# Moving the tensors that hold M by 32 bytes in a graph-attention kernel

## The chip, the cores and the metric

One core of a Trainium2 chip runs the kernel. The metric is the device time of one execution in microseconds (us). Three executions of the kernel before took 839.54, 839.82 and 840.02 us; the median is 839.82 us.

## What is computed

For each of 128 graphs of 128 nodes with 512 features, in float32:

```python
output = einsum('bni,io->bno', x, weight)
q = einsum('bni,io->bno', x, wq)
k = einsum('bni,io->bno', x, wk)
alpha = einsum('bno,bmo->bnm', q, k)
alpha = maximum(alpha, 0.0) * (adj != 0)
alpha = softmax(alpha, axis=1)
x = layernorm(x + einsum('bnm,bmo->bno', alpha, output))
```

Since alpha is x (wq wk^T) x^T, the kernel computes M from wq and wk once and then uses only M, of 512 by 512.

## The kernel before

The graphs are handled two at a time: 64 pairs, one pair to a half of the code, four halves to a round. For each pair TensorE (PE) computes Y, which is x times M (y_product, L324), then in one go V = x times weight and alpha from x and Y (v_product, L329), and last the product of the softmax with V (attend, L524). Y and V are computed by a scheme of seven block products instead of eight, named A11, A12, A22, S1, S2, S3 and S4; sums and differences of blocks are made by ScalarE (ACT), VectorE (DVE) and GpSimd (POOL).

Numbers are split into a high and a low part of type float32r, in tensors whose names end in _hi and _lo. Each block product (product, L315) is six matmuls: for two chunks of the contraction, high by high, high by low and low by high. The first operand of a matmul, the left one, is the one loaded as weights, 128 by 128, by a load of its own ahead of the matmul; the right one streams by (moving). So y_product has blocks of m_hi and m_lo as weights and 256 columns of xo_hi and xo_lo moving. v_product has blocks of xo_hi and xo_lo as weights and moves 384 columns of wy_hi and wy_lo (products A11, A12, A22 and S1) or 256 columns of wr_hi and wr_lo (products S2, S3 and S4). A trace row names the moving operand first and the weights second, as in `xo_hi,m_hi`.

In a half of the loop PE's order is written out by hand (half, L435): v A11, y A11, v S2, y S2, v S1, y S1, v S3, y S3, v A12, y A12, attend of the pair before, v A22, y A22, v S4, y S4. Each product waits for semaphores that tell that its operands are split and its bank is read out. The halves with both a y and a v product are those of pairs 2 to 61. Ahead of them stand the warm-up on zeros (L617), the product of wq and wk (L619), first_step (whole_y, L339, with M against 512 columns) and two first halves; behind them a tail without M (last_pairs, L552).

M is written once at the start: m_hi by ScalarE (L867, L873), m_lo by VectorE (L1261). Then PE alone reads it. minus_half holds two constants of -0.5 per partition, written by POOL (L1560) and read by one activation of ScalarE (L850) and by POOL's pow (L1529, L1648).

A tensor's address in a partition follows from the order of the sb calls (L55 on), each size padded to a multiple of 32 bytes. In the kernel before, m_hi starts at byte 16512 and m_lo at 30848, both 0 modulo 64; minus_half at 45184; wy_hi at 45216, and wy_lo, wr_hi, wr_lo, xo_hi, xo_lo, v_hi, v_lo, p_hi and p_lo all at 32 modulo 64, as are wq_hi, wq_lo, wk_hi and wk_lo. Every block that PE reads of them starts a multiple of 512 bytes behind the tensor's start.

Of the kernel before, what the change touches and what calls it, by code (L numbers as in the profile page):

```python
# [6 lines left out]
F32R = mybir.dt.float32r  # L7
# [6 lines left out]
P = 128  # L14
BANK = 512
HALF = 256
# [19 lines left out]
def graph_attention_layernorm(nc, xt, x, adjt, w, wqt, wkt, out):  # L36
# [10 lines left out]
    with ctx:  # L47
        def sb(name, shape, dt=F32, to=ctx):
            return to.enter_context(nc.sbuf_tensor(name, shape, dt))
# [2 lines left out]
            return ctx.enter_context(nc.semaphore(name))  # L52


        m_hi, m_lo = sb("m_hi", [P, 7, 2, HALF], F32R), sb("m_lo", [P, 7, 2, HALF], F32R)  # L55

        minus_half = sb("minus_half", [P, 2])
        wy_hi, wy_lo = sb("wy_hi", [P, 4, 2, BANK], F32R), sb("wy_lo", [P, 4, 2, BANK], F32R)
        wr_hi, wr_lo = sb("wr_hi", [P, 3, 2, HALF], F32R), sb("wr_lo", [P, 3, 2, HALF], F32R)
        xo_hi0, xo_lo0 = sb("xo_hi0", [P, 7, 2, HALF], F32R), sb("xo_lo0", [P, 7, 2, HALF], F32R)  # L60
# [1624 lines left out]
```

How the kernel before makes its waits and increments, by code:

```python
        @block.sync  # L229
# [4 lines left out]
            def next_raw(r, k):  # L234
                sp.wait_ge(x_lo_a[k % 2], (r * 2 + k // 2 - 1) * 2)
                sp.wait_ge(x_lo_s[k % 2], (r * 2 + k // 2 - 1) * 2)
                load_raw(r, k)
# [1 line left out]
            def half(r, k):  # L240
                q = r * 4 + k
                if there(r, k + 2):
                    if there(r, k):
                        sp.wait_ge(kept_done, q + 1)
                    sp.dma_start(adj_in[k % 2][:, :, :], adjt[q + 2, :, :, :]).then_inc(adj_loaded[k % 2], 16)
                if k % 2 == 0 and seven(r, k) and there(r, k + 5):
                    next_raw(r, k + 5)
                if there(r, k - 2):
                    sp.wait_ge(normalised, q - 1)
                    s = (k - 2) % 4
                    sp.dma_start(out_q[q - 2, :, :, :], x_in[s][:, :, :]).then_inc(stored[s], 16)
                if there(r, k + 1):
                    s = (k + 1) % 4
                    if there(r, k - 3):
                        sp.wait_ge(stored[s], (r + (k + 1) // 4) * 16)
                    elif q == 1:
                        sp.wait_ge(w_split, W_PARTS)
                        sp.wait_ge(wt_split, WT_PARTS)
                    sp.dma_start(x_in[s][:, :, :], x_q[q + 1, :, :, :]).then_inc(x_loaded[s], 16)
                if k % 2 == 0 and there(r, k) and there(r, k + 6):
                    next_raw(r, k + 6)
# [20 lines left out]
                load_raw(0, k)  # L283
            sp.wait_ge(m_split, M_PARTS)
            sp.wait_ge(x_lo_a[1], 2)
```

## Time and profile before

| | |
|---|---|
| median of three executions | 839.82 us |
| the profiled execution | 839.07 us |
| its span, first to last instruction | 837.3 us |
| TensorE matmuls (PE) | 828.3 us busy, 99%, 5815 |
| TensorE weight loads (PEld) | 805.0 us busy, 96%, 5815 |
| VectorE (DVE) | 719.7 us, 86% |
| ScalarE (ACT) | 622.7 us, 74% |
| GpSimd (POOL) | 641.3 us, 77% |
| mean granted clock of TensorE | 0.998 of 2.4 GHz |

The profile is of one execution. An engine's busy time is the union of its instructions. Matmuls are pipelined: each one's row is longer than the distance to the next one's start, so a busy PE says that it had something under way, not that it ran at its peak. The distance between two starts in the timeline is what a matmul costs in the stream.

### The profile page before, as it was taken

To read this page: it belongs to the slowest core of one execution; us is meant where nothing else is said; L and a number is where in the kernel's file an instruction comes from. 1 tells how busy PE (TensorE), PEld (TensorE's weight loads), DVE (VectorE), ACT (ScalarE), POOL (GpSimd) and SP (SyncE) were. 2 spreads that over 40 slices of the span, in tenths; PEclk is the share of its full clock that TensorE was granted. 3 is DMA by queue.
4 is the path that set the end of the run, shared out by engine and by line. 5 is a ranking of instruction groups with operands and counts; after the bars stand their busy time and mean duration, and the time that the engine had idled before them with its cause. 6 is when DMAs were issued, how large, how long until landed. Compare 5 with 4: busy or idle time off the path is not lost.

```text
span 837.3 us, 19933 instructions
## 1 busy us (share of the span) xinstructions
PE 828.3 (99%) x5815; PEld 805.0 (96%) x5815; DVE 719.7 (86%) x1811; ACT 622.7 (74%) x1634; POOL 641.3 (77%) x700
## 2 busy tenths in 40 slices
PE   9999999999999999999999999999999999999996
PEld 6999999999999999999999999999999999999995
DVE  6988888988888888888888888888889888889877
ACT  5577777777777777877777777777777777777775
POOL 2798787778778788778788788787788787788543
PEclk9999999999999999999999999999999999999999
DMA  8134443344344344343334343344343344343233
GB/s 296 47 97 154 141 139 132 124 130 153 131 145 132 113 138 157 116 159 132 113 134 160 113 162 128 117 132 163 113 157 118 132 132 151 125 154 118 89 120 127
DMA packets 55017, 112.78 MB, mean 135 GB/s; under 512 B 4304, under 2 KB 12752, under 8 KB 54992
## 3 DMA queue, kind: packets, MB, share of 16 engines
q1 hardware_dynamic: 54560, 111.69, 40.3%
q10 hardware_dynamic: 432, 0.79, 0.3%
q8 instruction: 12, 0.20, 0.1%
q14 instruction: 13, 0.11, 0.0%
HBM read 78.91 MB, written 33.55 MB: 134 GB/s over the span
## 4 chain that ended last, share of the span: by engine, by line
PE 99%; DVE 0%; POOL 0%; POOLq 0%; issue 0%; DVEq 0%; ACT 0%
PE banks L320 87%; PE banks L539 10%; PE banks L620 1%; PE banks L618 1%; DVE x_in L1392 0%; POOLq L47 0%; POOL rstd L1529 0%; PE banks L549 0%; DVE x_in L1463 0%; DVEq L47 0%; DVE v_lo L1040 0%; ACT v_hi L1026 0%; DVE zeros L1298 0%; POOL offset L1531 0%; DVE neg_mean L1444 0%
## 5 line engine op out<-in xcount | busy, mean ns | idle before, releaser
L320 PE MATMUL banks<-xo_hi,m_hi 128*128 128x256 f32 (+1 forms) x884 | 249.4, 282 | 0.0
L320 PE MATMUL banks<-xo_lo,m_hi 128*128 128x256 f32 (+1 forms) x884 | 248.9, 282 | 0.0
L320 PE MATMUL banks<-xo_hi,m_lo 128*128 128x256 f32 (+1 forms) x884 | 248.4, 281 | 0.0
L320 PE MATMUL banks<-wy_hi,xo_hi 128*128 128x384 f32 (+1 forms) x532 | 178.0, 335 | 0.0
L320 PE MATMUL banks<-wy_hi,xo_lo 128*128 128x384 f32 (+1 forms) x532 | 177.3, 333 | 0.0
L320 PE MATMUL banks<-wy_lo,xo_hi 128*128 128x384 f32 (+1 forms) x532 | 177.0, 333 | 0.0
L1470 POOL TENSOR_TENSOR xo_lo<-raw,xo_hi 128x768 fp32r<-128x768 f32 (+1 forms) x122 | 170.4, 1398 | 0.0
L320 PEld LDWEIGHTS banks<-xo_lo,m_hi 128*128 128x128 f32 x884 | 166.4, 188 | 0.8
L320 PEld LDWEIGHTS banks<-xo_hi,m_lo 128*128 128x128 f32 x884 | 166.1, 188 | 0.7
L320 PEld LDWEIGHTS banks<-xo_hi,m_hi 128*128 128x128 f32 x884 | 165.7, 187 | 1.1
L1043 DVE TENSOR_TENSOR vt<-banks,vt 128x256 f32<-128x256 f32 x305 | 127.3, 417 | 30.8 <-PE banks L320 27.9
L1043 DVE TENSOR_TENSOR yt<-banks,yt 128x256 f32<-128x256 f32 x310 | 129.5, 418 | 25.4 <-ACT yt L708 15.3
L1470 POOL TENSOR_TENSOR wy_lo<-yt,wy_hi 128x384 fp32r<-128x384 f32 (+2 forms) x93 | 101.8, 1095 | 58.5 <-ACT wy_hi L723 32.8
L1529 POOL TENSOR_TENSOR rstd<-var_eps,minus_half 128x2 f32<-128x2 f32 x63 | 45.3, 719 | 91.6 <-DVE var_eps L1183 88.2
L1040 DVE TENSOR_TENSOR xo_lo<-raw,xo_hi 128x256 fp32r<-128x256 f32 (+1 forms) x126 | 113.8, 905 | 0.3 <-ACT xo_hi L856 0.2
L802 ACT ACTIVATE x_in<-x_in,offset,rstd 128x512 f32<-128x512 f32 x122 | 92.9, 809 | 24.9 <-POOL offset L1531 24.9
L320 PE MATMUL banks<-wr_hi,xo_lo 128*128 128x256 f32 x370 | 104.2, 282 | 0.0
L320 PE MATMUL banks<-wr_hi,xo_hi 128*128 128x256 f32 x370 | 104.0, 281 | 0.0
L320 PE MATMUL banks<-wr_lo,xo_hi 128*128 128x256 f32 x370 | 103.9, 281 | 0.0
L320 PEld LDWEIGHTS banks<-wy_hi,xo_hi 128*128 128x128 f32 x532 | 99.9, 188 | 2.4
L320 PEld LDWEIGHTS banks<-wy_lo,xo_hi 128*128 128x128 f32 x532 | 99.9, 188 | 2.4
L320 PEld LDWEIGHTS banks<-wy_hi,xo_lo 128*128 128x128 f32 x532 | 99.9, 188 | 0.0
(164 smaller groups left out, 1896.4 us busy)
## 6 DMA issues: line engine op xcount, KB each, us to landing
x_in<-in_x SPq DMA_DIRECT2D x64, 512.0 KB, 4.0
raw<-in_xt SPq DMA_DIRECT2D x62, 512.0 KB, 3.3
out_y<-x_in SPq DMA_DIRECT2D x62, 512.0 KB, 3.0
adj_in<-in_adjt SPq DMA_DIRECT2D x64, 128.0 KB, 2.2
wqt_raw<-in_wqt SPq DMA_DIRECT2D x4, 256.0 KB, 5.2
w_raw<-in_w SPq DMA_DIRECT2D x2, 512.0 KB, 7.4
out_y<-x_in SPq DMA_DIRECT2D x3, 256.0 KB, 2.3
wkt_raw<-in_wkt ACTq DMA_DIRECT2D x2, 256.0 KB, 4.3
```

Of the source, the lines that this page charges most:

```text
L320: last = nc.tensor.matmul(to, lt[:, c, :], rt[:, c, :], start=opens and c == n == 0, stop=c == 1 and n == 2, skip_group_check=not opens)
L539: last = nc.tensor.matmul(attended[b], p[:, b, :], v[:, cols], start=n == 0, stop=n == 2)
L618: nc.tensor.matmul(bank[2], zeros[:, 0:P], zeros[:, :], start=True, stop=True)
L620: return nc.tensor.matmul(m_bank[i], a[:, o, i * P:(i + 1) * P], b[:, o, :], start=first, stop=last)
L802: last = nc.scalar.activation(x_in[s][:, b, :], x_in[s][:, b, :], ACT.Identity, bias=offset[t][:, b:b + 1], scale=rstd[t][:, b:b + 1])
L1040: return nc.vector.tensor_tensor(lo, whole, hi.bitcast(F32), ALU.subtract)
L1043: return nc.vector.tensor_tensor(to, one, other, ALU.add)
L1470: return nc.gpsimd.tensor_tensor(lo, whole, hi.bitcast(F32), ALU.subtract)
L1529: nc.gpsimd.tensor_tensor(rstd[t][:, :], var_eps[t][:, :], minus_half[:, :], ALU.pow).then_inc(rstd_done, 1)
```

## The change

minus_half is allocated ahead of m_hi and m_lo instead of behind them. Its 8 bytes are padded to 32, so m_hi starts at 16544 and m_lo at 30880, both 32 modulo 64, and minus_half at 16512. All that is allocated behind them keeps its address. No instruction is added, removed or moved; those that touch M or minus_half carry another address.

```diff
+
+        minus_half = sb("minus_half", [P, 2])
         m_hi, m_lo = sb("m_hi", [P, 7, 2, HALF], F32R), sb("m_lo", [P, 7, 2, HALF], F32R)
-
-        minus_half = sb("minus_half", [P, 2])
         wy_hi, wy_lo = sb("wy_hi", [P, 4, 2, BANK], F32R), sb("wy_lo", [P, 4, 2, BANK], F32R)
```

## Rows read from the trace of the kernel before

**Rows 1.** The page: busy time, granted clock in 40 slices, chain by engine.

```profile
PE 828.3 (99%) x5815; PEld 805.0 (96%) x5815; DVE 719.7 (86%) x1811; ACT 622.7 (74%) x1634; POOL 641.3 (77%) x700
...
PEclk9999999999999999999999999999999999999999
...
PE 99%; DVE 0%; POOL 0%; POOLq 0%; issue 0%; DVEq 0%; ACT 0%
```

**Rows 2.** Waits of PE: total us, times, longest.

```profile
PE banks L618 <- DVE zeros L1298: 1.2, 1, 1.2
```

**Rows 3.** PE's groups by shape: out<-moving,weights, shape, count | busy, mean ns | idle before.

```profile
L320 PE MATMUL banks<-xo_hi,m_hi 128*128 128x256 f32 x868 | 243.1, 280 | 0.0
...
L320 PE MATMUL banks<-wy_hi,xo_hi 128*128 128x384 f32 x508 | 171.3, 337 | 0.0
...
L320 PE MATMUL banks<-wr_hi,xo_lo 128*128 128x256 f32 x370 | 104.2, 282 | 0.0
```

**Rows 4.** PE's timeline in the loop: start us, us, instruction.

```profile
402.55 0.40 PE L539 MATMUL banks<-v_hi,p_hi 128*128 128x512 f32 x1
...
414.47 0.28 PE L320 MATMUL banks<-xo_hi,m_hi 128*128 128x256 f32 x1
...
415.17 0.40 PE L539 MATMUL banks<-v_hi,p_hi 128*128 128x512 f32 x1
...
417.60 0.28 PE L320 MATMUL banks<-xo_hi,m_hi 128*128 128x256 f32 x1
...
418.19 0.29 PE L320 MATMUL banks<-xo_hi,m_lo 128*128 128x256 f32 x1
418.32 0.28 PE L320 MATMUL banks<-wr_hi,xo_hi 128*128 128x256 f32 x1
...
419.03 0.28 PE L320 MATMUL banks<-xo_hi,m_hi 128*128 128x256 f32 x1
...
419.73 0.34 PE L320 MATMUL banks<-wy_hi,xo_hi 128*128 128x384 f32 x1
...
420.77 0.28 PE L320 MATMUL banks<-xo_hi,m_hi 128*128 128x256 f32 x1
...
422.89 0.34 PE L320 MATMUL banks<-wy_hi,xo_hi 128*128 128x384 f32 x1
...
423.94 0.28 PE L320 MATMUL banks<-xo_hi,m_hi 128*128 128x256 f32 x1
...
426.05 0.34 PE L320 MATMUL banks<-wy_hi,xo_hi 128*128 128x384 f32 x1
```

**Rows 5.** PE's timeline in the tail, where M is not used.

```profile
817.79 0.28 PE L320 MATMUL banks<-wr_hi,xo_hi 128*128 128x256 f32 x1
...
818.50 0.39 PE L539 MATMUL banks<-v_hi,p_hi 128*128 128x512 f32 x1
...
821.01 0.27 PE L320 MATMUL banks<-wy_lo,xo_hi 128*128 128x128 f32 x1
...
822.01 0.28 PE L320 MATMUL banks<-wy_lo,xo_hi 128*128 128x128 f32 x1
...
823.00 0.28 PE L320 MATMUL banks<-wr_hi,xo_hi 128*128 128x256 f32 x1
...
825.16 0.40 PE L549 MATMUL banks<-v_hi,p_hi 128*128 128x512 f32 x1
...
825.86 0.28 PE L320 MATMUL banks<-xo_hi 128*128 128x256 f32 x1
...
826.57 0.28 PE L320 MATMUL banks<-wr_hi,xo_hi 128*128 128x256 f32 x1
...
827.29 0.40 PE L549 MATMUL banks<-v_hi,p_hi 128*128 128x512 f32 x1
```

**Rows 6.** The weight loads (PEld) in the tail; 16 distances lie between the two.

```profile
823.00 0.19 PEld L320 LDWEIGHTS banks<-wr_lo,xo_hi 128*128 128x128 f32 x1
...
824.92 0.19 PEld L320 LDWEIGHTS banks<-wy_hi,xo_lo 128*128 128x128 f32 x1
```

## The prediction

> **What bounds the kernel now.** I read first the head of the page and its chain of work that ended last. The reader is to see that TensorE (PE) is busy for 99% of the span, that the chain is PE for 99% of its length, and that the granted clock stands at the higher of its two levels, 2.4 GHz, all along [rows 1]. Then the waits: the only wait that PE's rows show is 1.2 us at the very start, for the zeros of the warm-up [rows 2]. So there is no wait to remove and no cover to lose: the time is the sum of the distances from one matmul's start to the next. A nanosecond more per matmul is a nanosecond on the end.
>
> The busy times of matmuls (280 ns and so on) overlap each other, so they are of no use for this. The distances in PE's timeline are. The groups of PE by shape say how many there are: each product of the code is six matmuls, two of each of three forms. 868 of each form have M as weights and 256 columns moving, which makes 434 products; 370 have weights from xo and the 256 columns of wr moving, which makes 185; 508 have weights from xo and 384 columns moving, 254 products [rows 3]. M is never a moving operand: y_product and whole_y hand it over as left operand, that is as weights.
>
> **Where alignment could show at all.** Before the change the kernel holds its own comparison: M's weights start at 0 modulo 64, the weights from xo at 32, and both kinds of 256-wide product have a moving operand at 32. In the loop the products come as wy, M, wr, M, wy, M, wr, M and so on: three times per half a run of 18 matmuls of 256 columns (M, wr, M) between wide ones, and once an M product alone ahead of attend, which makes the seven M products. I read the starts of the first matmul of each product [rows 4]:
> - three runs take 419.73 - 417.60 = 2.13, 422.89 - 420.77 = 2.12 and 426.05 - 423.94 = 2.11 us, mean 2.12 us;
> - inside the first, the M product ahead takes 0.72, wr 0.71 and the M product behind it 0.70 us: the M product behind twelve narrow matmuls isn't the slowest but the fastest, 0.70 / 6 = 0.117 us a matmul;
> - an M product alone takes 415.17 - 414.47 = 0.70 us.
>
> In the tail, where M is no longer used, the same widths run with all weights at 32 [rows 5]:
> - the first narrow product behind a wide one takes 818.50 - 817.79 = 0.71 us, and the one at 825.86 the same (826.57 - 825.86);
> - from then on it is slower: 18 matmuls of 256 columns take 825.16 - 823.00 = 2.16 us, which is 0.120 us each, and six more behind the product at 825.86 take 827.29 - 826.57 = 0.72 us.
>
> I read this as follows. A matmul starts when its weights are in. The load runs while the matmul before it streams. Behind a wide matmul there is slack, which a narrow product at 32 uses up in its first six matmuls; then the weight load sets the pace, 0.120 us. The loads of that stretch come at the same 0.12 us [rows 6]. That weight loads can set the pace is seen with 128 columns moving: nine distances there take 822.01 - 821.01 = 1.00 us, 0.111 us each and not half of 0.117 [rows 5]. M's weights keep 0.117 us in the sixth as in the eighteenth matmul, so their load is the shorter one. The one thing known to differ that would do this is where the weights start.
>
> **The change part by part.** Nothing is removed or added. minus_half goes from behind M to ahead of it; its 8 bytes are padded to 32. Everything behind keeps its address. It is at 0 modulo 64 before and after, so for POOL's pow (L1529) and ScalarE's one activation (L850) I cost it at nothing; both are off the chain, where POOL has 0% [rows 1]. The copies and subtractions that write M run before 30 us alone, 14 blocks in all. If each of them were 10 ns slower it would be 0.1 us, and no row says they would be.
>
> What is left is the weights. With M at 32 a run of 18 has the pace of the tail: the first product 0.71 us, the twelve matmuls behind it at 0.120 = 1.44, together 2.15 us against 2.12: +0.03 us. The loop's form, a half with both a y and a v product, occurs 60 times (pairs 2 to 61 for v); three runs each: 180 x 0.03 = +5.4 us. The M product alone: 0.71 against 0.70, 60 x 0.01 = at most 0.6 us, and 0.3 us taken since 0.01 is the last digit of the rows. The 14 M products of the first two halves: 14 x 0.01 = 0.1 us. The 48 M matmuls of 512 columns in the first steps have a load of 0.12 us under a matmul of 0.23 us, hidden: nothing. The wide matmuls of v likewise. Sum: +5.8 us.
>
> Bounds. Low: if the wr products of the loop, at 32 already and in the midst of such runs, show the pace to come, every M product goes only from 0.705 (a run's 2.12 less wr's 0.71, halved) to 0.71, which by the last digit of the rows is 0.005 to 0.01 more; with 0.007 it is 434 x 0.007 = +3.0 us. High: every 256-wide matmul of the loop at 0.120, no slack behind wide ones: 434 M products x (0.720 - 0.705) = 6.5 us and 180 wr products x (0.72 - 0.71) = 1.8 us, +8.3 us. I take 5.8 since the run of 18 in the tail is the nearest row to a run of 18 at 32. The profiled execution is 839.1 us (span 837.3 and 1.8 around it), the median of the runs 839.8; the sum made on the first gives 844.9, and on the median 845.6, which is the forecast.
>
> **Rivals.**
> - Slower, but by the wr pace: the slack of a run isn't used up as in the tail, because the loop's engines give it other breaks. +3.0 us, 842.8. For it: the wr product inside the first run of [rows 4] takes 0.71, not 0.72, and it stands behind M loads that build slack up again, so it says less than the tail.
> - No change, 839.8. The 3 ns come of something else in which M differs: M is written once and then only read, while xo is overwritten all along by ScalarE, POOL and VectorE; or M's place low in the memory. Against it: by the code nothing writes the blocks of xo any more while the products of the tail read them, and the distance there is an even 0.120, no mean of disturbed ones. For it: no row separates the address's last bits from its place.
> - A rule that would give this same rival: the Trainium skill, page "SBUF — State Buffer", section "Specifications (TRN2)", says that memory is read in lines of 16 bytes and that each crossing to a new line costs. Both places of M are multiples of 16, and so a load of 512 bytes crosses as many lines before and after; the rows at 0.117 and 0.120 are not told apart by that rule, for all weights start at a multiple of 16. So the trace speaks against its being the whole story.
> - Faster, 838.0. Place: the switch from M's loads at 0 to xo's loads at 32, where the last M matmul ahead of wr takes 418.32 - 418.19 = 0.13 us against 0.12 beside it [rows 4]. If unlike starts cost 0.01 us at a switch and M's own pace does not depend on its start, alike starts save 180 x 0.01 = 1.8 us. It decides if M's pace stays under 0.1175 us. Against it: the switch from the wide v products to M, unlike as well, costs nothing (0.72, 0.71, 0.70 follow).
>
> **How the numbers follow.** Forecast (pace of the tail) 0.50; slower by the wr pace 0.21; no change 0.22; faster 0.07. What a measurement of this kernel can tell from no change is about 0.2%, 1.7 us: slower than 841.5 has 0.71, within 0.22, faster than 838.1 has 0.07. The range takes in the no-change case with the spread of the runs before (839.5 at its low end) and both bounds: 839.5 to 848.1. It leaves out the faster case and what lies beyond the high bound. The likeliest case's own range is 844.0 to 848.1.
>
> **What would show it.** In the timeline after, a run M, wr, M takes 2.15 us and M's product behind wr 0.72 instead of 0.70; the distance of two attends, 415.17 - 402.55 = 12.62 us now [rows 4], grows to 12.72; the 384-wide and 512-wide distances keep theirs; PE shows no new wait; weight loads of M follow at 0.12 us in the run's second half. If runs stay at 2.12 us, the start of the weights doesn't matter and the no-change case holds; if they shorten to 2.10 or 2.11 with the 0.13 gone, the faster one. The forecast is wrong if the tail's 0.120 us comes of the operands there and not of their start.

## The result and the profile after

The changed kernel takes 846.67 us (median of six runs, 846.43 to 847.29) against 839.68 us before (six runs, 839.02 to 840.02). The ratio is 1.0086, with a 95% interval of 1.0075 to 1.0096: slower by 7.0 us. The forecast was 845.6 us, slower by 5.8.

The head of the page after, with the lines that answer to [rows 1]:

```profile
span 844.9 us, 19933 instructions
...
PE 835.8 (99%) x5815; PEld 811.5 (96%) x5815; DVE 717.3 (85%) x1811; ACT 625.7 (74%) x1634; POOL 641.9 (76%) x700
...
PEclk9999999999999999999999999999999999999998
...
PE 98%; DVE 1%; ACT 0%; POOL 0%; POOLq 0%; issue 0%; DVEq 0%
```

TensorE is as full as before and for 7.5 us longer, with the same 5815 matmuls. Its waits after (waiter, releaser: us in total, times, longest):

```profile
PE banks L618 <- DVE zeros L1298: 1.2, 1, 1.2
PE banks L320 <- DVE v_lo L1040: 0.2, 1, 0.2
```

One wait of 0.2 us is new, so the 7 us are not in waits [rows 2]. They are in the distances of the starts. PE's timeline after, at the first matmul of a product (start us, us, instruction), to be held against [rows 4]:

```profile
399.45 0.28 PE L320 MATMUL banks<-xo_hi,m_hi 128*128 128x256 f32 x1
...
400.16 0.28 PE L320 MATMUL banks<-wr_hi,xo_hi 128*128 128x256 f32 x1
...
400.88 0.28 PE L320 MATMUL banks<-xo_hi,m_hi 128*128 128x256 f32 x1
...
401.60 0.34 PE L320 MATMUL banks<-wy_hi,xo_hi 128*128 128x384 f32 x1
...
405.84 0.28 PE L320 MATMUL banks<-xo_hi,m_hi 128*128 128x256 f32 x1
...
406.55 0.39 PE L539 MATMUL banks<-v_hi,p_hi 128*128 128x512 f32 x1
...
407.93 0.33 PE L320 MATMUL banks<-wy_hi,xo_hi 128*128 128x384 f32 x1
...
409.00 0.28 PE L320 MATMUL banks<-xo_hi,m_hi 128*128 128x256 f32 x1
...
419.29 0.39 PE L539 MATMUL banks<-v_hi,p_hi 128*128 128x512 f32 x1
```

A run of 18 narrow matmuls takes 401.60 - 399.45 = 2.15 us, with products of 0.71, 0.72 and 0.72. The M product behind wr takes 0.72 where it took 0.70 [rows 4]. A half, from attend to attend, takes 419.29 - 406.55 = 12.74 us where it took 12.62. That is the 7 us: at the trace's own resolution of a nanosecond a half takes 12.740 against 12.627 us, and 60 x 0.113 = 6.8 us of the 7.0.

The wide matmuls behind a run changed too, though nothing of theirs moved. The kernel before at the same places:

```profile
403.92 0.33 PE L320 MATMUL banks<-wy_hi,xo_hi 128*128 128x384 f32 x1
...
404.97 0.28 PE L320 MATMUL banks<-xo_hi,m_hi 128*128 128x256 f32 x1
```

With 402.55 of [rows 4], attend took 1.37 us and the wy product behind it 1.05 (1.370 and 1.060 at a nanosecond); after, they take 407.93 - 406.55 = 1.38 and 409.00 - 407.93 = 1.07 us (1.385 and 1.066).

### The profile page after: what moved, and what is told of

Its sections match the earlier page's. It is cut to its first block, busy times and chain, and to the rows that moved or that the text cites. A ratio compares the mean times of both kernels' runs of the same rounds, so it can differ in the third digit from the quotient of the medians.

```text
span 844.9 us, 19933 instructions
## 1 busy us (share of the span) xinstructions
PE 835.8 (99%) x5815; PEld 811.5 (96%) x5815; DVE 717.3 (85%) x1811; ACT 625.7 (74%) x1634; POOL 641.9 (76%) x700
## 4 chain that ended last, share of the span: by engine, by line
PE 98%; DVE 1%; ACT 0%; POOL 0%; POOLq 0%; issue 0%; DVEq 0%
PE banks L320 86%; PE banks L539 10%; PE banks L620 1%; PE banks L618 1%; DVE x_in L1392 0%; DVE wy_lo L1040 0%; DVE v_lo L1040 0%; POOLq L47 0%; POOL rstd L1529 0%; PE banks L549 0%; ACT wy_hi L736 0%; ACT wy_hi L731 0%; DVE x_in L1463 0%; DVEq L47 0%; ACT v_hi L1026 0%
## 5 line engine op out<-in xcount | busy, mean ns | idle before, releaser
L320 PEld LDWEIGHTS banks<-xo_hi,m_hi 128*128 128x128 f32 x884 | 167.5, 190 | 0.9
```

Of the source, the lines that this page charges most:

```text
L320: last = nc.tensor.matmul(to, lt[:, c, :], rt[:, c, :], start=opens and c == n == 0, stop=c == 1 and n == 2, skip_group_check=not opens)
```

## The experiments

Three theories stood at the start. W is the prediction's: a weight load at 32 modulo 64 takes longer by itself. R: what counts is whether weights and moving operand start alike. P: it is M's place or what lies beside it. All edits to the kernel below are to the one before and concern allocations alone; "half" is the distance from attend to attend that the loop repeats.

### First four: the whole layout by 64, M at 16, and two with the rest at 0

```diff
+        ahead = sb("ahead", [P, 16])
         m_hi, m_lo = sb("m_hi", [P, 7, 2, HALF], F32R), sb("m_lo", [P, 7, 2, HALF], F32R)
```

> All tensors lie 64 bytes further than before, M still at 0 and the rest at 32 modulo 64. Theory W (a weight load that starts at 32 modulo 64 takes longer, 0.120 us a matmul against 0.117): as before, 839.7 us, half period 12.63 us. Theory R (what counts is whether weights and moving operand start alike modulo 64; alike is slower): 839.7 us too. Theory P (M's absolute place or what lies beside it): another time, towards 846.7 us.

839.66 us, ratio 1.000 (0.999 to 1.0009), half 12.627 us. So M's absolute place is nothing, if all moves along.

```diff
+        def m_at_offset(name, skip):
+            whole = sb(name, [P, 14 * HALF + 16], F32R)
+            return whole[:, skip:skip + 14 * HALF].rearrange("p (k c n) -> p k c n", k=7, c=2)
+
+        m_hi, m_lo = m_at_offset("m_hi", 4), m_at_offset("m_lo", 4)
```

> M's blocks start at 16 modulo 64, all else at 32 as before. W in its form with 64-byte pieces (a block of 512 bytes that starts off a multiple of 64 touches nine pieces and not eight): as in the changed kernel, 846.7 us, runs of 18 narrow matmuls 2.15 us. W in its form with 32-byte pieces: slower than that. Theory R (unlike starts are good): as before, 839.7 us.

843.58 us, ratio 1.0045 (1.0028 to 1.0062), half 12.693: between W and R, at neither's number.

```diff
         m_hi, m_lo = sb("m_hi", [P, 7, 2, HALF], F32R), sb("m_lo", [P, 7, 2, HALF], F32R)
-
-        minus_half = sb("minus_half", [P, 2])
         wy_hi, wy_lo = sb("wy_hi", [P, 4, 2, BANK], F32R), sb("wy_lo", [P, 4, 2, BANK], F32R)
...
-        ignored = sb("ignored", [P, 2])
...
+        minus_half = sb("minus_half", [P, 2])
+        ignored = sb("ignored", [P, 2])
...
+        pad_y = sb("pad_y", [P, 2])
         xo_hi = [xo_hi0, sb("xo_hi1", [P, 7, 2, HALF], F32R)]
...
+        pad_p = sb("pad_p", [P, 2])
         p_hi, p_lo = sb("p_hi", [P, 2, nodes], F32R), sb("p_lo", [P, 2, nodes], F32R)
...
```

> M, wy, wr, xo, v and p all start at 0 modulo 64. W: faster than before; the wr product goes from 0.71 to 0.70 us and a run of 18 from 2.12 to 2.10 us, which is 180 x 0.02 = 3.6 us less, 836 us, and a little more if moving operands profit as well. R: all pairs alike, as in the changed kernel, 846.7 us. P: 839.7 us.

844.72 us, ratio 1.0059 (1.0042 to 1.0076). W wanted 836: it went the other way. The halves are not even alike any more; they repeat 12.746, 12.714, 12.693 and 12.707 us. "All at 0" holds modulo 64 alone: by the sizes of what was moved and padded, modulo 256 M, wy, wr and the first buffer of xo start alike, the second buffer of xo and both of v 64 bytes further, and p 128 bytes further.

The same with minus_half ahead of M and 32 bytes of padding behind it, so that M alone is at 32:

> M at 32, all else that TensorE reads at 0 modulo 64. W: M's loads slow, xo's loads fast: M products 0.71 to 0.72 us and wr products 0.70 us, some 843 us. R: M is unlike xo again, as before, and wr alike with xo, as before: 839.7 us. P: 846.7 us.

843.56 us, ratio 1.0046 (1.0029 to 1.0063), with halves of 12.613 to 12.786 us. Here too the second buffer of xo lies 64 bytes further modulo 256 than the first; of the ten whole kernels of this document these two alone have that, and in them alone does the loop go through halves of several lengths. No theory survives these four: W and R each fail at all_at_0 or m32_rest0, and P at place64, since a place that moved with all else cost nothing.

### TensorE alone, pair by pair

```python
for n in (256, 128, 384):
    for wo in OFFS:             # 0, 16, 32, 48: start of the weights
        for mo in OFFS:         # start of the moving operand
            for k in range(6):
                mm(wo, mo, BANK, k)
            for k in range(24):
                last = mm(wo, mo, n, k)
```

> TensorE alone: 48 stretches of 24 matmuls without waits, each behind 6 of 512 columns; n = 256, 128, 384 columns moving, for each the weights' start and the moving operand's start at 0, 16, 32, 48 modulo 64 (wt_a to wt_d, mv_a to mv_d). It computes nothing of the reference and copies x to the output, so its time is no measure; the distances of the starts are. W: at 256 columns 0.117 us with weights at 0 whatever the moving start, 0.120 at 16, 32 and 48. R: 0.120 where both starts are alike, 0.117 where not. Theory I, formed on the four runs before (the cost is of the two read streams meeting in the memory, so it depends on the pair and on how far apart in time the two run): a pair's pace is its own in a long stretch, 32 with 32 at 0.120, 0 with 32 at 0.117, 0 with 0 above 0.117. If the other engines make the difference, all pairs run alike here.

Mean distance of the last twelve matmuls of a stretch, in ns. The tensors a to d start at 128, 208, 32 and 112 modulo 256 when their places are added:

| 256 columns | moving a | b | c | d |
|---|---|---|---|---|
| weights a | 120.1 | 118.3 | 118.5 | 117.4 |
| weights b | 118.8 | 118.3 | 117.9 | 116.7 |
| weights c | 120.0 | 119.3 | 120.0 | 120.0 |
| weights d | 117.5 | 120.0 | 118.8 | 118.3 |

With 384 columns the same pairs take 173.3 to 180.0 ns, with 128 columns all sixteen 111.6 to 111.7. Four stretches in its timeline, two pairs with 256 and with 128 columns (merged: start, us, count):

```profile
50.35 1.79 PE L88 MATMUL banks<-mv_d,wt_b 128*128 128x256 f32 x14
63.09 1.72 PE L88 MATMUL banks<-mv_c,wt_c 128*128 128x256 f32 x13
117.03 1.84 PE L88 MATMUL banks<-mv_d,wt_b 128*128 128x128 f32 x15
129.35 1.73 PE L88 MATMUL banks<-mv_c,wt_c 128*128 128x128 f32 x14
```

The first two are (1.79 - 0.28) / 13 = 0.116 and (1.72 - 0.28) / 12 = 0.120 us a matmul; the last two, with 0.27 taken off for the last one, 0.112 both. So three things are shown. The difference exists with every other engine idle. It belongs to the pair, not to the weights' start: weights a alone have 117.4 to 120.1 ns. And at 128 columns, where the distance no longer follows the columns, none of the four starts makes it longer. The last two end W.

Two limits of the table. The loop's own pair before the change, weights at 128 and moving operand at 160 modulo 256, is not in it, and the nearest modulo 64, weights a with moving c, took 118.5 ns where 117 was expected. And all alike is not one pace: with both operands at the same start it is 120.1 and 120.0 ns at 128 and 32 (a, c), but 118.3 at 208 and 112 (b, d); with 384 columns the same four take 173.3 and 173.3 against 175.5 and 175.5.

### TensorE alone, the loop's order

```python
for at in LAYOUTS:              # starts of m_hi, m_lo, xo, wy, wr, v, p
    layout(at)                  # four halves: the loop's matmuls in its order, no waits
```

> TensorE alone runs the loop's matmuls in the loop's order (four halves, no waits, no other engine at work), for 20 layouts one after the other, given as starts modulo 128 of m_hi, m_lo, xo, wy, wr, v, p. It computes nothing of the reference and copies x to the output, so its time is no measure; the length of a half in each layout is. Theory I (the read streams of weights and moving operand meet in the memory, and nothing outside TensorE takes part): 12.63 us a half for the layout of before, 12.74 for that of the change, 12.69 for M at 16, 12.71 for all at 0, 12.70 for M at 32 and the rest at 0, as in the kernels. If only the start modulo 64 counts, the layouts with M at 64 or xo at 96 give 12.63 again. If the other engines have a part in it, all layouts come closer together, or all below 12.63. From the table of pairs M at 16, xo at 48, wy and wr at 0 should be the shortest: 42 x 0.1167 + 18 x 0.1175 + 24 x 0.1733 + 6 x 0.228 = 12.55 us.

Here the layouts of before and of the change took the same 12.640 us, 12.627 and 12.740 in the kernels: a miss. M at 64 gave 12.633 and xo at 96 12.667, so that xo's 64 bytes were not without effect either. The layout that the table of pairs made the shortest, 12.55 us, took 12.68 to 12.70, by where v and p lay: a second miss, and the table does not add up to a half. In this run the tensors lay 128 bytes further apart from one to the next than in the kernels, so bits above the last six had changed. The next run gave every tensor its kernel's place modulo 2048:

> As loopform (TensorE alone, the loop's matmuls in their order, four halves to a layout, x copied to the output), but with every tensor at the kernels' own places modulo 2048; in loopform they lay 128 bytes further apart from tensor to tensor, and the layouts of before and of the change took the same 12.64 us there. Theory I2 (the meeting of the two read streams depends on more bits of the addresses than the last six): with the true places a half takes 12.63 us in the layout of before, 12.74 in that of the change, 12.69 with M at 16, 12.71 with all at 0 and 12.70 with M at 32 and the rest at 0. Theory E (waits and the other engines make the difference): before and change alike again, as in loopform. 27 more layouts show which steps of M, xo, wy, wr, v and p matter, 64, 128, 256, 512 and 1024 bytes among them; a layout under 12.60 us is worth a kernel.

All five kernels come back, to the nanosecond where a kernel's halves are all alike:

| layout | half in the kernel, us | half with TensorE alone, us |
|---|---|---|
| before | 12.627 | 12.627 |
| the change | 12.740 | 12.740 |
| M at 16 | 12.693 | 12.693 |
| all at 0 | 12.746, 12.714, 12.693, 12.707 | 12.693, 12.707, 12.746 |
| M at 32, rest at 0 | 12.786, 12.683, 12.613 among them | 12.786, 12.683, 12.613 |

In its timeline the first matmul of the first and fourth attend, three halves apart, for five layouts: before, the change, M at 64, M at 256 and M at 288 (256 + 32):

```profile
58.76 0.40 PE L174 MATMUL banks<-v_hi,p_hi 128*128 128x512 f32 x1
...
96.64 0.40 PE L174 MATMUL banks<-v_hi,p_hi 128*128 128x512 f32 x1
...
109.33 0.39 PE L174 MATMUL banks<-v_hi,p_hi 128*128 128x512 f32 x1
...
147.55 0.39 PE L174 MATMUL banks<-v_hi,p_hi 128*128 128x512 f32 x1
...
414.13 0.40 PE L174 MATMUL banks<-v_hi,p_hi 128*128 128x512 f32 x1
...
452.19 0.40 PE L174 MATMUL banks<-v_hi,p_hi 128*128 128x512 f32 x1
...
617.51 0.40 PE L174 MATMUL banks<-v_hi,p_hi 128*128 128x512 f32 x1
...
655.39 0.40 PE L174 MATMUL banks<-v_hi,p_hi 128*128 128x512 f32 x1
...
668.09 0.39 PE L174 MATMUL banks<-v_hi,p_hi 128*128 128x512 f32 x1
...
706.31 0.39 PE L174 MATMUL banks<-v_hi,p_hi 128*128 128x512 f32 x1
```

The kernel with M at 16 is not the 16 of the sweep below: its longer tensors also push m_lo by 64 bytes and all behind it by 128, and its row has these places. In the fence, 37.88 / 3 = 12.63, 38.22 / 3 = 12.74, 38.06 / 3 = 12.69, then 37.88 and 38.22 again. M's start as it moves against the rest, in us a half: 0: 12.627, 16: 12.680, 32: 12.740, 48: 12.673, 64: 12.687, 96: 12.673, 128: 12.727, 160: 12.773, 256, 512 and 1024: 12.627, 288 and 544: 12.740. When M alone moves, the length repeats every 256 bytes, tried from 0 and from 32, and 64 bytes are not neutral.

### Back to the kernel: the half change, and 64 bytes

```diff
+        ahead = sb("ahead", [P, 16])
         m_hi, m_lo = sb("m_hi", [P, 7, 2, HALF], F32R), sb("m_lo", [P, 7, 2, HALF], F32R)
+        behind = sb("behind", [P, 48])
```

> M keeps its start modulo 64 (0), but lies 64 bytes further against everything else, which moves 256 bytes. If only the start modulo 64 counts: as before, 839.7 us. Theory I2, by the length of a half that TensorE alone showed with M at 64: 12.687 against 12.627 us, which is 60 ns for each of 60 halves, +3.6 us, 843.3 us.

842.99 us, ratio 1.0043 (1.0026 to 1.0059), half 12.687. Two attends of its timeline, 418.02 - 405.33 = 12.69:

```profile
405.33 0.40 PE L541 MATMUL banks<-v_hi,p_hi 128*128 128x512 f32 x1
...
418.02 0.40 PE L541 MATMUL banks<-v_hi,p_hi 128*128 128x512 f32 x1
```

M is at 0 modulo 64 here as in the kernel before, and the kernel is slower. "At 32 modulo 64" is not the cause.

```diff
+        ahead = sb("ahead", [P, 8])
-        m_hi, m_lo = sb("m_hi", [P, 7, 2, HALF], F32R), sb("m_lo", [P, 7, 2, HALF], F32R)
+        m_hi = sb("m_hi", [P, 7, 2, HALF], F32R)
+        between = sb("between", [P, 56])
+        m_lo = sb("m_lo", [P, 7, 2, HALF], F32R)
```

> Only m_hi lies 32 bytes further against the rest, m_lo stays: a half of the change in tensors, two thirds of it in weight loads (m_hi is loaded for four of a product's six matmuls). A cost per load at 32 modulo 64: 2/3 of +7.0 = +4.7 us, 844.3 us. Theory I2, by TensorE alone: 12.673 us a half, 46 ns more, +2.8 us, 842.5 us.

842.51 us, ratio 1.0036 (1.0023 to 1.0048), half 12.673: the number of the layout, 842.5, and not two thirds of the change's cost. The interval, +1.9 to +4.0 us, leaves out +4.7. With TensorE alone, m_lo by itself at 32 also took 12.673 us: half as many loads and the same 46 ns, and both together 113. That is no price for each load.

### A better layout

> As loopform2, with 55 other layouts (the first is that of before): sweeps of wr, wy, M and p over the 256 bytes behind which everything repeated in loopform2, and 26 at random in steps of 32. It looks for the shortest half. Theory I2: the first takes 12.627 us again; the rest spread between 12.60 and 12.80, as 32 layouts did in loopform2.

The first layout took 12.627 us again, the rest 12.573 to 12.793. Shortest is M at 0, wy at 96, wr at 0, xo, v and p at 32 modulo 256. Its first and fourth attend, 37.72 / 3 = 12.573:

```profile
564.54 0.40 PE L197 MATMUL banks<-v_hi,p_hi 128*128 128x512 f32 x1
...
602.26 0.40 PE L197 MATMUL banks<-v_hi,p_hi 128*128 128x512 f32 x1
```

```diff
         minus_half = sb("minus_half", [P, 2])
+        ahead_wy = sb("ahead_wy", [P, 16])
         wy_hi, wy_lo = sb("wy_hi", [P, 4, 2, BANK], F32R), sb("wy_lo", [P, 4, 2, BANK], F32R)
+        ahead_wr = sb("ahead_wr", [P, 40])
         wr_hi, wr_lo = sb("wr_hi", [P, 3, 2, HALF], F32R), sb("wr_lo", [P, 3, 2, HALF], F32R)
+        ahead_xo = sb("ahead_xo", [P, 8])
         xo_hi0, xo_lo0 = sb("xo_hi0", [P, 7, 2, HALF], F32R), sb("xo_lo0", [P, 7, 2, HALF], F32R)
```

> M stays at 0 against the rest, wy goes 64 bytes further (96) and wr to 0 modulo 256, xo, v and p as before; no instruction differs. Theory I2, by TensorE alone (the shortest of the 55 layouts, 12.573 us a half against 12.627): 54 ns less for 60 halves, -3.2 us, 836.4 us. If a layout found with TensorE alone does not carry over to the kernel: 839.7 us.

836.37 us against 839.33, ratio 0.9964 (0.995 to 0.9977): faster than both kernels, as forecast. Its page, and two attends 414.22 - 401.65 = 12.57 us apart:

```profile
span 834.5 us, 19933 instructions
...
PE 825.3 (99%) x5815; PEld 801.6 (96%) x5815; DVE 721.8 (86%) x1811; ACT 622.2 (75%) x1634; POOL 640.2 (77%) x700
```

```profile
401.65 0.40 PE L542 MATMUL banks<-v_hi,p_hi 128*128 128x512 f32 x1
...
414.22 0.40 PE L542 MATMUL banks<-v_hi,p_hi 128*128 128x512 f32 x1
```

This kernel also says what the tail's 0.120 us came of. The weights of the tail's run of 18 come from xo, whose start is the same as before; only the moving wr and wy have other starts. Its first matmul, its seventh, and attend behind its last:

```profile
820.32 0.28 PE L323 MATMUL banks<-wr_hi,xo_hi 128*128 128x256 f32 x1
...
821.03 0.28 PE L323 MATMUL banks<-wy_hi,xo_hi 128*128 128x256 f32 x1
...
822.39 0.39 PE L552 MATMUL banks<-v_hi,p_hi 128*128 128x512 f32 x1
```

The run takes 822.39 - 820.32 = 2.07 us, where it took 2.16 before [rows 5] and still takes 2.16 in the changed kernel and in place64, which leave these operands as they were against each other. Its last twelve matmuls go at (822.39 - 821.03) / 12 = 0.113 us and not at 0.120. With all at 0 the run takes 2.11 us, but there xo's second buffer and wr no longer start alike modulo 256, so that row doesn't part weights from pair.

```diff
+        ahead_p = sb("ahead_p", [P, 48])
         p_hi, p_lo = sb("p_hi", [P, 2, nodes], F32R), sb("p_lo", [P, 2, nodes], F32R)
+        behind_p = sb("behind_p", [P, 16])
```

> As wy96_wr0, and p_hi and p_lo 192 bytes further. With wr at 0 alone that step of p took 20 ns off a half of TensorE alone (12.600 against 12.620). If such steps add up: 12.553 us a half, -4.4 us, 835.2 us. If they don't, since a step changes what follows it: at or above the time of wy96_wr0, 836.4 us.

837.62 us, ratio 0.9978 (0.9969 to 0.9987), half 12.593, 20 ns longer than without the step where 20 ns less were seen in another layout. Gains of single steps don't add up: attend alone went from 1.370 to 1.392 us.

## Why the prediction was right in its number and wrong in a step

- **What bounds the kernel.** Held. A matmul's distance in TensorE's stream is the whole cost; nothing hid it and no wait grew by more than 0.2 us.
- **The run of 18.** Held as a size: 2.15 us forecast, 2.15 measured, with 0.72 for the M product behind wr. In the finer numbers a run in mid-half went from 2.114 to 2.147, the one behind attend from 2.130 to 2.147; the three together grew by 0.083 us a half, 5.0 us in all against the 5.4 of the sum.
- **The M product alone.** 0.709 against 0.703 us, 60 x 0.006 = 0.4 us, where 0.3 was taken.
- **The wide matmuls: mis-sized.** The sum put those of v and the loop's attend at nothing. They cost 1.370 to 1.385 for attend, 1.060 to 1.066 for the wy product behind it, and about 0.003 us in the others together: 60 x 0.024 = 1.4 us. This term is what separates +5.8 from +7.0, while the run came out 0.4 us under its term. At 0.17 to 0.23 us a matmul they are not paced by loads of 0.112, and yet a change of operands that are not their own moves them.
- **The step that failed is the cause.** "The one thing known to differ that would do this is where the weights start", and with it that M's load is the shorter one. The distances at 128 columns are the same at all four starts tried (111.6 to 111.7 ns in sixteen pairs), M at 64 is at 0 modulo 64 and costs 60 ns a half, and with all at 0 the kernel gets slower and not faster. What the runs put in its place: the distance depends on the starts of weights and moving operand together, with a period of 256 bytes in M's moves, and on more than the pair itself, for the pairs' paces and the gains of single steps don't add up to a half. The prediction named this as what would make it wrong: that the tail's 0.120 us comes of the operands there and not of the weights' start. It does, as the tail at 0.113 us with the same weights shows. The row fitted by luck: in the tail weights and moving operand have the starts of the changed kernel, all at 160 modulo 256. With all at 0, where the reason should have held as well, it misled by nearly 9 us (836 foretold, 844.7 measured).
- **The rivals.** The no-change case and the faster one are out: the interval begins at +0.75%. The one slower by the wr pace (842.8) is out as well. That something other than the address sets M apart, its being written once or its place, is out by place64 and by TensorE alone giving both lengths with nothing written.
- **The rule on lines.** The paces at 0.120 and 0.1167 us in the pairs stand with starts that are all multiples of 16. By the Trainium skill, page "SBUF — State Buffer", section "Specifications (TRN2)", whose lines have 16 bytes, none of these layouts would differ by that rule alone; the trace shows that they do, and the measurement decides.
- **What stays open.** Why a pair has its pace. That the reads for the loads and those for the moving operand meet in the memory fits all of it (a period in the address, no effect where only the load counts, an effect of what runs beside), but it is argued, not shown: no row has the reads themselves. The Trainium skill, page "SBUF — State Buffer", section "Who interferes with whom", has TensorE read weights and moving operand through two ports of their own that wait for no one. The trace shows that the pace at 256 columns depends on the two starts together (116.7 to 120.1 ns with the other engines idle), so somewhere on that way the two are not independent; where, no run here shows.

## What to carry to other kernels

Where TensorE is busy from end to end and streams narrow matmuls, the places of its operands against each other are a knob of some tenths of a per cent up to 1.7% (12.573 to 12.793 us a half with TensorE alone; 836.4 to 846.7 us, 1.2%, among the kernels built here), free of any instruction; and any edit of the allocations that moves them against each other turns it unasked, so a small loss or gain after such an edit may be nothing else. Don't go by a rule such as "all at 32 modulo 64": run the loop's matmuls alone, in their order and at their places modulo 256, for many layouts in one program, and take the best; five kernels' halves came back from that to the nanosecond, and three more were foretold by it (12.687, 12.673 and 12.573 us). A difference between two kinds of work in one trace (0.117 and 0.120 here) is a fair price, but its cause needs a run in which only the supposed cause changes.

## What the runs showed of the hardware that was not expected

- A layout's pattern is exact: without any other engine at work a half took 12.627 us three times over, as in the kernel with all engines at work, so the reads and writes of VectorE, ScalarE, GpSimd and the DMA queues (135 GB/s) cost TensorE's stream nothing that the halves show.
- The length of a half repeats with M's start every 256 bytes (12.627 at 0, 256, 512 and 1024; 12.740 at 32, 288 and 544) and has no order within: 12.673 at 96, 12.773 at 160.
- A 384-column matmul depends on the pair more than a 256-column one: 173.3 to 180.0 ns, against 116.7 to 120.1.
- At 128 columns the distance is 111.7 ns at all sixteen pairs of starts tried.
- Equal starts are not one case: at multiples of 32 bytes (a, c) a pair of 256 columns takes 120.0 to 120.1 ns, 16 bytes off them (b, d) 118.3.
